# Row sums of an attention stage folded on GpSimd, with one ones matmul per chunk

## The diff under test

VectorE no longer folds `acc` and no longer makes `accd`. GpSimd builds the whole sum in an fp32 tile `gsum` (fold, then the diagonal tiles of AB), adds the C tile and writes it as bf16 to `accf`. The row sum is one matmul over `accf`, and comes one ring item later. The reuse of an `et` tile of AB or C waits for GpSimd instead of the row sum's matmuls. GpSimd's weight loads are interleaved with the sums, and the tile `lnr` is gone.

```diff
                 if it[0] == "C":
-                    due.append((3, ("RS", h, c, 0)))
+                    due.append((4, ("RS", h, c, 0)))
...
                     if kind == "RS":
                         ci = 4 * h + c
-                        e.wait_ge(vM, MASK_DONE[ring_pos("C", h, c)])
-                        if c:
-                            e.wait_ge(vA, FOLD_DONE[ci])
-                            e.wait_ge(vD, DIAG_DONE[ci])
-                            e.matmul(sc[:, 0:512], one[:, :], ACCF[ci % 2][:, :], start=True, stop=False)
-                            e.matmul(sc[:, 128:512], one[:, :], ACCD[ci % 2][:, :], start=False, stop=False)
-                            e.matmul(sc[:, 0:128], one[:, :], ab[:, 0:128], start=False, stop=False)
-                        else:
-                            e.matmul(sc[:, 0:512], one[:, :], ab[:, 0:512], start=True, stop=False)
-                            e.matmul(sc[:, 128:512], one[:, :], ab[:, 512:896], start=False, stop=False)
-                        e.matmul(sc[:, 384:512], one[:, :], ab[:, 896:1024], start=False, stop=False)
-                        e.matmul(sc[:, 256:512], one[:, :], cc[:, 0:256], start=False, stop=True).then_inc(pS, 1)
+                        e.wait_ge(gS, GC_DONE[ci])
+                        e.matmul(sc[:, 0:512], one[:, :], ACCF[ci % 2][:, :], start=True, stop=True).then_inc(pS, 1)
...
-                        e.activation(out=lnr[:, :], in_=sc[:, 0:512], func=AF.Ln).then_inc(aE, 1)
+                        e.activation(out=INV[ci % 2][:, :], in_=sc[:, 0:512], func=AF.Ln).then_inc(aE, 1)
...
                         if kp == "pair":
                             e.wait_ge(vA, ADD_DONE[rp])
+                        elif kp == "AB":
+                            e.wait_ge(gS, GAB_DONE[4 * hp + cp])
                         else:
-                            e.wait_ge(pS, ring_pos("RS", hp, cp) + 1)
-                            if kp == "AB" and cp:
-                                e.wait_ge(vD, DIAG_DONE[4 * hp + cp])
+                            e.wait_ge(gS, GC_DONE[4 * hp + cp])
...
+                        if j == 1 and ci >= 2:
+
+                            e.wait_ge(gS, GF_DONE[ci - 1 if c > 1 else ci - 2])
                         e.tensor_tensor(out=acc[:, :], in0=prev[:, :], in1=et[:, :], op=ALU.add).then_inc(vA, 1)
-                        if j == 2 * c - 1:
...
-                            e.tensor_tensor(out=ACCF[ci % 2][:, :], in0=acc[:, 0:512], in1=acc[:, 512:1024],
-                                            op=ALU.add).then_inc(vA, 1)
...
-                            e.tensor_tensor(out=ACCD[ci % 2][:, :], in0=et[:, 128:512], in1=et[:, 512:896],
-                                            op=ALU.add).then_inc(vD, 1)
...
+                def sum_ab(r):
...
+                    if c:
+
+                        e.wait_ge(vA, ADD_DONE[ring_pos("pair", h, c, 2 * c - 1)])
+                        e.tensor_tensor(out=gsum[:, :], in0=acc[:, 0:512], in1=acc[:, 512:1024], op=ALU.add).then_inc(gS, 1)
+                        e.wait_ge(vM, MASK_DONE[r])
+                        e.wait_ge(gS, n + 1)
+                        e.tensor_tensor(out=gsum[:, :], in0=gsum[:, :], in1=et[:, 0:512], op=ALU.add).then_inc(gS, 1)
+                        e.wait_ge(gS, n + 2)
+                        e.tensor_tensor(out=gsum[:, 128:512], in0=gsum[:, 128:512], in1=et[:, 512:896], op=ALU.add).then_inc(gS, 1)
+                    else:
+                        e.wait_ge(vM, MASK_DONE[r])
+                        e.tensor_copy(gsum[:, 0:128], et[:, 0:128]).then_inc(gS, 1)
+                        e.tensor_tensor(out=gsum[:, 128:512], in0=et[:, 128:512], in1=et[:, 512:896], op=ALU.add).then_inc(gS, 1)
+                    e.wait_ge(gS, GAB_DONE[ci] - 1)
+                    e.tensor_tensor(out=gsum[:, 384:512], in0=gsum[:, 384:512], in1=et[:, 896:1024], op=ALU.add).then_inc(gS, 1)
+
+                def sum_c(r):
...
+                    e.tensor_copy(ACCF[ci % 2][:, 0:256], gsum[:, 0:256]).then_inc(gS, 1)
+                    e.wait_ge(vM, MASK_DONE[r])
+                    e.tensor_tensor(out=ACCF[ci % 2][:, 256:512], in0=gsum[:, 256:512], in1=et[:, 0:256], op=ALU.add).then_inc(gS, 1)
...
+                for i in range(R):
+                    for u in ENDS[i - 1] if i else []:
+                        if UNITS[u][0] in "VKQ" and UNITS[u][0] != "QS":
+                            load_next(u)
+                    if RING[i][0] == "AB":
+                        sum_ab(i)
+                    elif RING[i][0] == "C":
+                        sum_c(i)
```

More of the change, by code:

```diff
@@ L80 @@
 ADD_DONE = {}
-FOLD_DONE = {}
-DIAG_DONE = {}
+GF_DONE = {}
+GAB_DONE = {}
+GC_DONE = {}
 n_ = 0
-nd_ = 0
+ng_ = 0
 for r_ in range(R):
@@ L87 @@
     if k_ == "pair":
-        if j_ == 0:
-            ADD_DONE[r_] = n_ + 1
-        else:
[L91 to L98, removed]
+        n_ += j_ > 0
+        ADD_DONE[r_] = n_ + (j_ == 0)
+    if k_ == "AB":
+        if c_:
+            GF_DONE[4 * h_ + c_] = ng_ + 1
+        ng_ += 4 if c_ else 3
+        GAB_DONE[4 * h_ + c_] = ng_
+    if k_ == "C":
+        ng_ += 2
+        GC_DONE[4 * h_ + c_] = ng_
 UNITS = []
@@ L243, in build_nc @@
         att = ([(f"et{i}", [128, 1024], BF16) for i in range(NET)] + [("acc", [128, 1024], F32)]
-               + [(f"accf{i}", [128, 512], BF16) for i in range(2)] + [(f"accd{i}", [128, 384], BF16) for i in range(2)]
-               + [("lnr", [128, 512], F32)] + [(f"inv{i}", [128, 512], F32) for i in range(2)]
+               + [(f"accf{i}", [128, 512], BF16) for i in range(2)] + [("gsum", [128, 512], F32)]
+               + [(f"inv{i}", [128, 512], F32) for i in range(2)]
                + [(f"oT{i}", [128, S], BF16) for i in range(2)]
@@ L250, in build_nc @@
         ET, t = t[0:NET], t[NET:]
-        acc, ACCF, ACCD, lnr, INV, oT, WST, QT, wtT = t[0], t[1:3], t[3:5], t[5], t[6:8], t[8:10], t[10:12], t[12:14], t[14]
+        acc, ACCF, gsum, INV, oT, WST, QT, wtT = t[0], t[1:3], t[3], t[4:6], t[6:8], t[8:10], t[10:12], t[12]
         st.close()
         st, t = area([(f"ot{10 + i}", [128, S], BF16) for i in range(4)]
-                     + [("bs1", [128, 512], F32), ("padb", [128, 7680 // 2 + (NET - 6) * 1024], BF16)]
+                     + [("bs1", [128, 512], F32), ("padb", [128, 5120], BF16)]
                      + [(f"poT{i}", [128, S], BF16) for i in range(2)]
@@ L275, in build_nc @@
         aW = sem("aW")
-        vM, vA, vD, vC, vX, vR, vN = [sem(n) for n in ("vM", "vA", "vD", "vC", "vX", "vR", "vN")]
+        vM, vA, vC, vX, vR, vN = [sem(n) for n in ("vM", "vA", "vC", "vX", "vR", "vN")]
         v0s, vSt, vAg, vNb, vT, vQs, vTh, vQ, v2 = [sem(n) for n in ("v0s", "vSt", "vAg", "vNb", "vT", "vQs", "vTh", "vQ", "v2")]
-        gB = sem("gB")
+        gB, gS = sem("gB"), sem("gS")
         dX = [sem(f"dX{i}") for i in range(4)]
@@ L361, in scores @@
                         ci = 4 * h + c
-                        rab = ring_pos("AB", h, c)
-                        ab = ET[EXP_OF[rab] % NET]
-                        cc = ET[EXP_OF[ring_pos("C", h, c)] % NET]
-                        e.wait_ge(vM, MASK_DONE[ring_pos("C", h, c)])
-                        if c:
-                            e.wait_ge(vA, FOLD_DONE[ci])
-                            e.wait_ge(vD, DIAG_DONE[ci])
-                            e.matmul(sc[:, 0:512], one[:, :], ACCF[ci % 2][:, :], start=True, stop=False)
-                            e.matmul(sc[:, 128:512], one[:, :], ACCD[ci % 2][:, :], start=False, stop=False)
-                            e.matmul(sc[:, 0:128], one[:, :], ab[:, 0:128], start=False, stop=False)
-                        else:
-                            e.matmul(sc[:, 0:512], one[:, :], ab[:, 0:512], start=True, stop=False)
-                            e.matmul(sc[:, 128:512], one[:, :], ab[:, 512:896], start=False, stop=False)
-                        e.matmul(sc[:, 384:512], one[:, :], ab[:, 896:1024], start=False, stop=False)
-                        e.matmul(sc[:, 256:512], one[:, :], cc[:, 0:256], start=False, stop=True).then_inc(pS, 1)
+                        e.wait_ge(gS, GC_DONE[ci])
+                        e.matmul(sc[:, 0:512], one[:, :], ACCF[ci % 2][:, :], start=True, stop=True).then_inc(pS, 1)
                         return
@@ L528, in exps @@
                         e.wait_ge(pS, r + 1)
-                        if ci:
-                            e.wait_ge(aI, ci)
-                        e.activation(out=lnr[:, :], in_=sc[:, 0:512], func=AF.Ln).then_inc(aE, 1)
-                        e.wait_ge(aE, r + 1)
                         if ci >= 2:
                             e.wait_ge(vN, ci - 1)
-                        e.activation(out=INV[ci % 2][:, :], in_=lnr[:, :], func=AF.Exp, scale=-1.0).then_inc(aI, 1)
+                        e.activation(out=INV[ci % 2][:, :], in_=sc[:, 0:512], func=AF.Ln).then_inc(aE, 1)
+                        e.wait_ge(aE, r + 1)
```

(52 more changed lines are left out.)

## What the kernel has to compute

```python
xn = layernorm(x)
q, k, v = rope(xn @ wq), rope(xn @ wk), xn @ wv        # per head
scores = q @ k.T / sqrt(128) + causal
attn = softmax(scores)
out = (attn @ v) @ wo
w_t = clip(round(weight / (mean(abs(weight)) + 1e-10)), -1, 1)
ffn = xn @ (w_t * scale).T + bias
return x + out + ffn
```

## The kernel as it stood

| | |
|---|---|
| time, median of 3 runs | 1490.05 us (1488.75 to 1490.68) |
| the profiled execution: time; span of its slowest core | 1491.23 us; 1489.5 us |
| TensorE matmuls busy | 1405.7 us (94%) |
| VectorE busy | 764.1 us (51%) |
| ScalarE busy | 586.7 us (39%) |
| GpSimd busy | 113.4 us (8%) |
| TensorE in the chain that ended last | 80% |

### One profiled run, no edit

The page is one execution under the profiler, slowest core; times in us unless marked ns, Lnnn a source line. Parts: engine busy times, 40 slices in busy tenths (PEclk is TensorE's granted clock), DMA queues, the critical chain, the costliest instruction groups (busy, mean ns, idle before and its releaser), DMA issues.

```text
span 1489.5 us, 24473 instructions; the slowest of 8 cores (1476.4 to 1489.5 us)
## 1 busy us (share of the span) xinstructions
PE 1405.7 (94%) x7842; PEld 767.5 (52%) x7986; DVE 764.1 (51%) x1301; ACT 586.7 (39%) x771; POOL 113.4 (8%) x96
## 2 busy tenths in 40 slices
PE   2677999999999999999999999999999999999998
PEld 1444674474475466466457447544444444444444
DVE  3556437736746855986995886774420110110121
ACT  3444366666666555555555555554310000000000
POOL 0000000000000000000000000000011121121132
PEclk9979999999999999999999999999999999999999
DMA  8851723435344224397377566227664353455253
GB/s 209 189 184 33 98 64 93 79 94 113 80 92 101 38 47 72 85 155 150 75 135 146 107 128 128 58 90 180 161 190 144 82 151 113 96 133 118 85 155 128
DMA packets 173562, 170.58 MB, mean 115 GB/s; under 512 B 72448, under 2 KB 138112, under 8 KB 171392
## 3 DMA queue, kind: packets, MB, share of 16 engines
q1 hardware_dynamic: 104848, 113.17, 27.8%
q0 software_dynamic: 57792, 33.56, 17.5%
q10 hardware_dynamic: 10800, 22.29, 4.0%
HBM read 157.45 MB, written 36.70 MB: 130 GB/s over the span
## 4 chain that ended last, share of the span: by engine, by line
PE 80%; DVE 8%; DMA 6%; issue 4%; ACT 1%; DVEq 0%; ACTq 0%; SPq 0%; POOLq 0%
PE pj L350 22%; PE pj L340 14%; PE sc L467 7%; PE sc L450 6%; PE pj L467 4%; PE pv L467 4%; PE pj L330 3%; PE pv L450 3%; PE pj L450 3%; DVE tt L648 2%; PE sc L384 2%; PE pv L408 2%; PE pv L407 2%; PE sc L383 2%; DMA wk_s<-wk 2%
## 5 line engine op out<-in xcount | busy, mean ns | idle before, releaser
L551 ACT ACTIVATE et<-sc,bias 128x1024 bf16<-128x1024 f32 x320 | 315.2, 985 | 252.0 <-PE sc L384 154.2
L340 PE MATMUL pj<-wv_s,xnT 128*128 128x256 bf16 x2048 | 246.8, 274 | 11.9 <-ACT xnT L502 8.9
L350 PE MATMUL pj<-xnT,wk_s 128*128 128x512 bf16 x1000 | 241.1, 381 | 13.0 <-ACT xnT L502 11.9
L350 PE MATMUL pj<-xnT,wq_s 128*128 128x512 bf16 x999 | 242.8, 383 | 1.3 <-issue 0.2
L340 PEld LDWEIGHTS pj<-wv_s,xnT 128*128 128x128 bf16 x2048 | 200.3, 98 | 56.0 <-issue 12.8
L648 DVE TENSOR_TENSOR tt<-rr,tab_s 128x1024 bf16<-128x1024 bf16 x128 | 156.9, 1226 | 13.3
L350 PEld LDWEIGHTS pj<-xnT,wk_s 128*128 128x128 bf16 x1024 | 99.7, 98 | 123.8 <-issue 14.9
L350 PEld LDWEIGHTS pj<-xnT,wq_s 128*128 128x128 bf16 x1024 | 100.3, 99 | 115.1 <-issue 4.1
L668 DVE TENSOR_TENSOR acc<-acc,et 128x1024 f32<-128x1024 f32 x96 | 117.4, 1222 | 48.6 <-ACT et L551 47.5
L734 DVE TENSOR_TENSOR ob<-sc,xa 128x512 f32<-128x512 f32 x32 | 22.1, 692 | 185.1 <-PE sc L467 185.1
L789 POOL TENSOR_TENSOR xa<-xa,bs 128x512 f32<-128x512 f32 x64 | 80.9, 1264 | 358.3 <-DMA xa<-x 237.7
(11 more groups left out here) (97 smaller groups left out, 1518.3 us busy)
## 6 DMA issues: line engine op xcount, KB each, us to landing
wst<-wf SPq DMA_DIRECT2D x64, 512.0 KB, 4.5
xst<-x SPq DMA_DIRECT2D x16, 1024.0 KB, 7.7
xa<-x SPq DMA_DIRECT2D x64, 256.0 KB, 4.1
y<-ob ACTq DMA_DIRECT2D x64, 256.0 KB, 3.9
wk_s<-wk POOLq DMA_DIRECT2D x8, 1024.0 KB, 11.7
wv_s<-wv POOLq DMA_DIRECT2D x8, 1024.0 KB, 10.9
wq_s<-wq POOLq DMA_DIRECT2D x8, 1024.0 KB, 11.6
wtT_scr<-wtT SPq DMA_DIRECT2D x32, 256.0 KB, 3.4
```

Source lines behind the costliest of these rows:

```text
L340: mm = e.matmul(bank[:, (k // 16) * 256:(k // 16 + 1) * 256], cols(xnT, eb * S + tile * 128, 128, NT * S), cols(wv, eb * 256, 256, NT * 25 ...
L350: mm = e.matmul(bank[:, :], cols(w, s * 256 + (a % 2) * 128, 128, NT * 256), cols(xnT, s * S + c * 512, 512, NT * S), start=(s == 0), stop ...
L551: e.activation(out=ET[x % NET][:, 0:n], in_=sc[:, 0:n], func=AF.Exp, scale=INV_SQRT_D, bias=bias3[:, :]).then_inc(aE, 1)
```

## Timing with the edit

Slower: a run takes 3.1% more time than it did.

The changed kernel takes 1536.39 us (median of 4 runs, 1535.88 to 1536.64) against 1490.34 us of the kernel before on the same chip: 1.0311 times the time, 95% interval 1.0293 to 1.0329, so 46 us slower. Later runs were on other chips, some us apart, so they are compared by their ratio to the kernel before on the same chip, disturbed runs left out. By the intervals given, a difference of two such ratios is good to some 4 us.

The account below looks back on a forecast made before the run. TensorE was taken to set the time in the attention stage. Of 24 us saved 17 stay; busy stretches add 30 to 40 and the tail 5, some 25 us slower: 1514 us, between 1467 and 1542.

Parts of the forecast that it names:

- One matmul for a row sum in place of five saves 24 us: Attention stage: dropping four matmuls per row sum frees TensorE about 0.39 us for each of 64 chunks, some 24 us.
- VectorE and GpSimd take turns, so that the busy stretches grow by 30 to 40 us: Busy attention stretches: mostly no SBUF reads at once, 23.4 us of work per 20, so TensorE waits 30 to 40 us.
- the 7 of the 24 us that the prediction counted as lost there: Matmul saving in the busy stretches: not kept; the rest of the stage keeps 17 of the 24 us.
- a first chunk's sums at 2.5 us: GpSimd's estimated time for the sums of a head's first chunk, 2.5 us, against about 5.0 for a later chunk.
- its 280 of GpSimd work: Attention stage: GpSimd's added sums total 280 us over the stage's 917, or 6.1 in each 20 us.
- The 250 us of busy stretches: Part of the attention stage where VectorE is nearly full: about 250 us, taken to grow by 30 to 40 us.
- "The row sum is asked for one item later, so the length of the series alone is bearable": Attention stage: one item more before the row sum covers GpSimd's series, about 5.0 us for a later chunk; no cost counted.
- The tail, 5 us for the last row sum: Last row sum follows its chunk at once, so TensorE waits there for GpSimd's whole series, about 5 us.

## Looking back

### Why the prediction was right on the side and short in the size

The main cause of the 46 us is that GpSimd and VectorE take turns. With GpSimd's sums cut to 8 columns and all else of the change in place, the kernel went from 1.0311 to 0.9989 of the time before, 48 us less; and the kernel before, given the same GpSimd work on a tile that no engine waits for, became 39 us slower (1.0263). The trace shows how: VectorE's copies of 0.29 us last 1.24 to 1.26 us when they start beside a GpSimd operation of 512 columns, until that is over. From 180 us to the end of the stage copies, rotations, masks and conversions took 103 us more than before, twice the 50 us of folds that VectorE gave up, and TensorE waited for masks and scaled outputs. The second cause is the later place of the row sum, 21 to 25 us.

Point by point:

- **One matmul for a row sum in place of five saves 24 us: right, as far as the runs show.** With the sums cut and the row sum back at its old place the kernel takes 0.9848 of the time before, 22.6 us less. The 24 us was not measured by itself. In that kernel the attention stage ends 34 us earlier (1064.7 for 1098.9) and the tail is 13 us longer. The 34 us are, as an estimate, the 24 of matmuls, 8 of waits that the kernel before has and this one has not (4.3 for an output tile, 3.7 for masks), and 2 of lowered clock behind the first of them. So relief of 10 us in the stage and a tail 13 us longer, neither in the prediction, nearly cancel: that the saving shows almost whole is luck.
- **VectorE and GpSimd take turns, so that the busy stretches grow by 30 to 40 us: right, and near in size.** With the 7 of the 24 us that the prediction counted as lost there, this makes 37 to 47 us for the sums. Cutting the sums gave 44 us with the row sum at its old place and 48 at the new one. The busy stretches were the right place: in 620 to 660 us TensorE worked 32.10 of 40 us in place of 39.16, with a granted clock of 0.87. The prediction worked out a first chunk's sums at 2.5 us; by its own proportion they are 2.8, which adds 5 us to its 280 of GpSimd work and changes little. The 250 us of busy stretches from which it worked stand in no row shown ahead of it. The Trainium skill (SBUF — State Buffer, Who interferes with whom) states that the pair of ports which VectorE and GpSimd share is an exclusive lock, held for a whole instruction. The trace agrees, with 1.24 us for a copy of 0.29, and also with the exception that the section makes for an instruction with at most one input in SBUF (outside the modes that use both ports): the product that reads its other operand from PSUM kept 687 ns, also in the 10 cases where it started beside a GpSimd operation.
- **"The row sum is asked for one item later, so the length of the series alone is bearable": the step that failed.** The series was bearable, with 2.2 us of waiting for a sum in the whole run. But the later row sum was taken for slack only, at no cost. The reciprocal and the scaled output, and with it the PSUM bank in which the next chunk but one sums its values, come an item later too, and behind the two-item chunk that opens a head there was no item to spare. With the row sum put back alone the kernel took 1515.01 us on its chip, 1.0140 of the time before in place of 1.0311, 25 us less, and the waits for a scaled output fell from 25.1 us to 1.8; with the sums cut, putting it back gave 21 us. The source showed the distance ahead of any run: a bank goes to every second chunk (`PV[ci % 2]`), and the opening chunk of a head has two items.
- **The tail, 5 us for the last row sum: wrong in kind.** TensorE waited 2.2 us there. The tail, from the end of the attention stage on, grew by 14 us for another reason, not in the prediction: GpSimd's output-weight load, in program order behind all sums, started at 1122.9 us in place of 1018.4 and ran beside the loads of the heads' outputs. With the load put ahead of the last sums alone, the tail was back at 391.6 us, and the kernel at 1.0251 of the time before; since the stage then lost some 5 us, the net was only 9 us.

The account: 22.6 us gained with the sums cut and the row sum in its old place, 44 lost by the sums, 25 by the later row sum, which makes 46; the other way round it is 48 for the sums and 21 for the row sum. Had the row sum stayed at three items, the time would have been 1.0140 of that before, 1511 us where the kernel before takes 1490.34, next to the 1514 predicted. So the some 21 us by which the forecast fell short are about the one term that it put at nothing. The lowered clock is part of these costs and was not measured by itself. An estimate from the windows of 40 us between 180 and 1100 us: what their granted clocks lack to 1.00 adds up to 19 us after and 2 before, so the clock in the attention stage took at most 17 of the 46 us, less where TensorE stood idle anyway.

### What to carry to other kernels

Before work is moved from VectorE to GpSimd, add the busy times of both over the fullest stretch, not over the run. By an estimate from VectorE's busy time before, less its folds, and 12 us of GpSimd in 40, the two came to 40 to 42 of 40 us in the windows from 220 to 300 us, where TensorE lost under 1 us in each, and to 45 to 47 in seven windows from 580 to 980 us, where it lost some 7 us in each of three and under 1 in each of four. So the sum tells where the loss can fall, not how large it is. Here the move made VectorE slower by 103 us where it took 50 away, and the kernel with GpSimd work that nobody waits for lost 39 us too. When a step is put one item later to give its inputs time, follow what its output frees, to the shortest case of the loop: here that cost 21 to 25 us. And an engine that gets new work in program order delays everything that it issues behind it, loads above all: here one by 104 us.

### What was not expected of the hardware

The turn-taking weighs most, in proportion, on short operations: a copy of 0.29 us grew to 0.49 to 0.56 us in the mean, the 1.23 us product only to 1.39. The fp32 sums over 1024 columns kept 1223 ns in the mean of 96, though both their operands lie in SBUF. That is no exception: GpSimd's series starts only when a chunk's last of them is done, and in the trace none of the 96 meets a GpSimd operation. The first sums of the chunks, which read bf16, sometimes do: the 8 of 48 that start beside one last 1.41 us in the mean, up to 1.85, and the 37 that meet none 1.22. GpSimd's fold took 1290 ns in the mean where VectorE's took 692. The Trainium skill (GPSIMD Engine Reference, Engine selection) puts two-input elementwise operations at about twice VectorE's time, and the trace agrees with 1.9.
